# The node phase of a graph network kernel: batch norm applied after the transpose, node by node

## The chip, the cores and the metric

The kernel runs on one core of a Trainium2 chip. A core has a matrix engine (TensorE, PE in the profile), a vector engine (VectorE, DVE), a scalar engine (ScalarE, ACT), a general engine (GpSimd, POOL) and a queue engine for transfers (SyncE, SP); each goes through its own list of instructions in order and waits for the others on semaphores. TensorE reads SBUF and writes PSUM. What counts is the time on the device in microseconds; lower is better.

## The reference

Two layers over a graph with N = 3125 nodes of F = 64 features and E = 103125 directed edges (`dst` is sorted).

```python
h = maximum(layernorm(x), 0)
# layer 0
total = batch_norm(concat(h[src], h[dst], edge_attr) @ W_full + b_full, bn1_g, bn1_b)
filter, core = split(total, 2)
atom_update = segment_sum(sigmoid(filter) * softplus(core), dst)
mu, var = atom_update.mean(0), atom_update.var(0)            # over the nodes, one of each per feature
y = bn2_g * (atom_update - mu) * rsqrt(var + 1e-5) + bn2_b
x = x + softplus(h + y)
# layer 1
h = maximum(layernorm(x), 0)
deg = segment_sum(1, dst); dis = where(deg > 0, rsqrt(max(deg, 1)), 0)
out = segment_sum((h @ W)[src] * dis[src] * dis[dst], dst) + b
x = x + out
```

## The kernel before, in words

The kernel is a chain of blocks, each with a program for every engine. Gathering and the edge matmuls of layer 0 take most of the time (to about 1160 us), then the messages are formed and summed over windows of destinations into `agg`; that ends at about 1367 us. `agg` lies feature-major in SBUF: 64 partitions hold the 64 features, a 65th (row F) the degree, and a node is a column, so that the sums over the nodes which batch norm wants run along a partition. What follows wants the nodes on the partitions: block t of 128 nodes at `[:, t, :]`, in HI = 25 blocks.

The node phase is the last block of the program (from L1036 on). It goes in four quarters of 7, 7, 7 and 4 blocks:

- VectorE takes the statistics of `agg` in seven pieces (L1190), aggregates them (L1192), and works out in a chain of one-column operations the scale and the shift of every feature (`ab[:, 0]`, `ab[:, 1]`; ScalarE gives the root, L1299). `step` makes it wait for each of them. It then writes two diagonal matrices, `by_scale` (L1197, with a 1 for the degree) and `by_shift` (L1200).
- TensorE waits for both (L1353). For each block it does two fp32 matmuls into PSUM: the block of `agg` as weights against `by_scale` (L1356), which transposes and scales in one, and a matrix of ones against `by_shift` (L1357), accumulated onto it, which adds the shift to every node. After each quarter it signals `v_ps`.
- VectorE waits for the two node-major loads (X2 is x, H2 is h; three transfers that SP issues at the start of the phase, L1118 to L1121), and adds H2 to each quarter as it arrives (L1207), copies the degree out (L1208) and clips the sum of the quarter before (L1212) for ScalarE's Exp and Ln (L1304, L1306).
- The row maximum of the degrees goes through TensorE (L1360) into `ps_row`, to decide which of two paths the rest takes. Then come x + softplus (L1220, L1223), the second layer norm (L1226 to L1252), its split into three bf16 parts (L1255, L1258, L1320, L1323), and the products with the count matrix in six chunks of 512 nodes and a small one (L1375, L1381), each with its output matmuls (L1098, L1100). GpSimd has one large operation in between (L1156).
- ScalarE converts the counts of the first chunk in five pieces between its other work (L1294).

Nothing plans this order: it is the order of the code on each engine, and the semaphores. Banks: the four quarters lie in `bank_o` and `bank_hm`, which the products use later.

Of the kernel before, what the change touches and what calls it, by code (L numbers as in the profile page):

```python
# [26 lines left out]
P = 128  # L27
# [10 lines left out]
def build_gnn(nc, x, src, dst, edge_attr, w_full, b_full, bn1_g, bn1_b, bn2_g, bn2_b, w1, b1, x_blocks, out):  # L38
    fp32, i32, bf16, i16, u8 = (mybir.dt.float32, mybir.dt.int32, mybir.dt.bfloat16, mybir.dt.int16, mybir.dt.uint8)
    ALU, ACT, AX = mybir.AluOpType, mybir.ActivationFunctionType, mybir.AxisListType  # L40
# [84 lines left out]
    with ctx:  # L125
        def sb(name, shape, dt=fp32, scope=None):
            return (scope or ctx).enter_context(nc.sbuf_tensor(name, shape, dt))

        def psum(name, shape, scope):
            return scope.enter_context(nc.psum_tensor(name, shape, fp32))  # L130

        def sem(name):
            return ctx.enter_context(nc.semaphore(name))
# [902 lines left out]
        with ExitStack() as st:  # L1036
# [5 lines left out]
            DEG, ONES, ROOT, DIS, MEAN, SUM, RSTD, ROWS, SPARE = range(9)  # L1042
            ab = sb("ab", [F + 1, 2], fp32, st)
            mv2 = sb("mv2", [F, 6], fp32, st)
            ones_f = sb("ones_f", [F, P], fp32, st)
            by_scale, by_shift = sb("by_scale", [F + 1, F + 1], fp32, st), sb("by_shift", [F, F + 1], fp32, st)
            deg_max, few = sb("deg_max", [P, 2], fp32, st), sb("few", [1, 1], i32, st)
# [16 lines left out]
            ps_l = [psum(f"ps_l{k}", [F, 512], st) for k in range(2)]  # L1064
            ps_row = psum("ps_row", [1, P], st)
            banks_v = [bank_o[0], bank_o[1], bank_hm[0], bank_hm[1]]
# [7 lines left out]

            pad_set, ones_set2 = sem("pad_set"), sem("ones_set2")
            nodes_in, small, rstd2, exp2_r = sem("nodes_in"), sem("small"), sem("rstd2"), sem("exp2_r")
# [38 lines left out]
            with nc.Block() as block:  # L1115
# [59 lines left out]
                def _(v):  # L1175
# [11 lines left out]

                    nc.vector.memset(ab[:, 0:1], 1.0)
                    for k in range(NSTAT):
# [5 lines left out]
                    step(nc.vector.reciprocal(mv2[:, 4:5], mv2[:, 3:4]))  # L1195
                    step(nc.vector.tensor_tensor(ab[0:F, 0:1], mv2[:, 4:5], gb2[:, 0:1], ALU.mult))
                    nc.vector.tensor_scalar(by_scale[:, :], ident[0:F + 1, 0:F + 1], ab[:, 0:1], None, ALU.mult).then_inc(diag, 1)  # L1197
                    step(nc.vector.tensor_tensor(mv2[:, 5:6], mv2[:, 0:1], ab[0:F, 0:1], ALU.mult))
                    step(nc.vector.tensor_tensor(ab[0:F, 1:2], gb2[:, 1:2], mv2[:, 5:6], ALU.subtract))
                    nc.vector.tensor_scalar(by_shift[:, :], ident[0:F, 0:F + 1], ab[0:F, 1:2], None, ALU.mult).then_inc(diag, 1)  # L1200
                    v.wait_ge(nodes_in, 48)

                    for q in range(len(quarters) + 1):
                        if q < len(quarters):
                            t0, t1 = quarters[q]
                            v.wait_ge(v_ps, q + 1)
                            nc.vector.tensor_tensor(T1[:, t0:t1, :], ps_v[q][:, :, 0:F], H2[:, t0:t1, :], ALU.add).then_inc(node_r, 1)  # L1207
                            nc.vector.tensor_copy(nrow[:, DEG, t0:t1], ps_v[q][:, :, F]).then_inc(deg_r, 1)  # L1208
                        if q >= 1:
                            t0, t1 = quarters[q - 1]  # L1210
                            v.wait_ge(node_r, q)
                            nc.vector.tensor_scalar(T2[:, t0:t1, :], T1[:, t0:t1, :], CAP, None, ALU.min).then_inc(low_r, 1)  # L1212
# [11 lines left out]
                    for h, (t0, t1) in enumerate(halves2):  # L1224
                        v.wait_ge(x1_r, h + 1)
                        nc.vector.reduce_sum(nrow[:, SUM, t0:t1], X2[:, t0:t1, :], axis=AX.X).then_inc(sum_r, 1)  # L1226
                    v.wait_ge(row_ps, 1)
                    step(nc.vector.tensor_reduce(deg_max[0:1, 1:2], ps_row[:, :], axis=AX.X, op=ALU.max))
                    step(nc.vector.tensor_scalar(few[:, :], deg_max[0:1, 1:2], 255.5, None, ALU.is_lt))
# [60 lines left out]
                def _(a):  # L1290
# [16 lines left out]
                    a.preload_act_table_set("sqrt_and_others")  # L1307
                    a.wait_ge(small, 8)
                    nc.scalar.activation(nrow[:, ROOT, :], nrow[:, ONES, :], ACT.Sqrt).then_inc(dis_r, 1)
# [39 lines left out]
                def _(pe):  # L1349
                    pe.sem_inc(rows_used, 2)  # L1350
                    sums.start_tensor(pe)
                    pe.wait_ge(ones_set2, 1)
                    pe.wait_ge(diag, 2)  # L1353
                    for q, (t0, t1) in enumerate(quarters):
                        for t in range(t0, t1):
                            nc.tensor.matmul(ps_v[q][:, t - t0, :], agg[:, t * P:(t + 1) * P], by_scale[:, :], start=True, stop=False)  # L1356
                            last = nc.tensor.matmul(ps_v[q][:, t - t0, :], ones_f[:, :], by_shift[:, :], start=False, stop=True)  # L1357
                        last.then_inc(v_ps, 1)
                    pe.wait_ge(row_r, 1)
                    nc.tensor.transpose(ps_row[:, :], deg_max[:, 0:1], ident[:, :]).then_inc(row_ps, 1)  # L1360

# [67 lines left out]
```

## Time and profile before

| | us |
|---|---|
| median of 3 runs | 1514.9 (1510.78 to 1517.59) |
| the profiled execution | 1522.31 |
| its span | 1520.5 |
| TensorE busy | 1299.3 (85%) |
| VectorE busy | 998.5 (66%) |
| ScalarE busy | 649.3 (43%) |
| GpSimd busy | 988.2 (65%) |

The shares are averages over the whole program; the node phase begins at 1369.9 us and has its own limits, so they say little of it. A row of the trace gives a start and a duration in microseconds counted from the span's start. "x24" means that so many like instructions are merged in the row. Matmul ends are modelled. The column PEclk is the clock that TensorE was granted, as a share of 2.4 GHz. In brackets behind a row stands how long the engine had been idle before it and which instruction ended that.

### The profile page before, as it was taken

To read this page: it belongs to the slowest core of one execution; us is meant where nothing else is said; L and a number is where in the kernel's file an instruction comes from. 1 tells how busy PE (TensorE), PEld (TensorE's weight loads), DVE (VectorE), ACT (ScalarE), POOL (GpSimd) and SP (SyncE) were. 2 spreads that over 40 slices of the span, in tenths; PEclk is the share of its full clock that TensorE was granted. 3 is DMA by queue.
4 is the path that set the end of the run, shared out by engine and by line. 5 is a ranking of instruction groups with operands and counts; after the bars stand their busy time and mean duration, and the time that the engine had idled before them with its cause. 6 is when DMAs were issued, how large, how long until landed. Compare 5 with 4: busy or idle time off the path is not lost. (4 is left out here: it accounts for less than half of the span.)

```text
span 1520.5 us, 27684 instructions
## 1 busy us (share of the span) xinstructions
PE 1299.3 (85%) x5885; PEld 630.4 (41%) x5891; DVE 998.5 (66%) x3220; ACT 649.3 (43%) x951; POOL 988.2 (65%) x878
## 2 busy tenths in 40 slices
PE   1389999999999999989998999999973588887498
PEld 1333333333334333333333333333321578876255
DVE  7147777677677677767775777677755588982621
ACT  0124434344343343333443334343332999943642
POOL 5177777777777777777777777777750699970000
PEclk9999999999999999999999999899995799995699
DMA  1345555555455455555554555455534788801000
GB/s 56 99 98 134 136 129 125 133 119 138 121 130 138 114 139 132 125 126 124 135 137 112 130 126 136 123 126 135 127 93 183 306 291 319 307 16 44 1 7 15
DMA packets 248314, 197.06 MB, mean 130 GB/s; under 512 B 188657, under 2 KB 195504, under 8 KB 241865
## 3 DMA queue, kind: packets, MB, share of 16 engines
q1 hardware_dynamic: 193321, 116.96, 27.4%
q10 hardware_dynamic: 29088, 52.97, 11.2%
q0 software_dynamic: 25856, 26.53, 10.1%
q8 instruction: 25, 0.41, 0.1%
q14 instruction: 24, 0.20, 0.0%
HBM read 140.16 MB, written 56.99 MB: 130 GB/s over the span
## 5 line engine op out<-in xcount | busy, mean ns | idle before, releaser
L450 POOL DMA_INDIRECT Z<-h_tab,idx x808 | 804.1, 995 | 276.7 <-issue 253.8
L596 PE MATMUL ps_tot<-hot_t,B_win 64*128 64x512 f32 x404 | 388.1, 1092 | 0.0
L484 DVE TENSOR_SCALAR hot_key<-iota_key,key 128x800 bf16<-128x800 int16 x808 | 359.4, 445 | 0.0
L633 PE MATMUL ps_cnt<-hot_key,hot_lo 128*128 128x416 bf16 (+1 forms) x1616 | 335.2, 367 | 0.0
L633 PEld LDWEIGHTS ps_cnt<-hot_key,hot_lo 128*128 128x128 bf16 x1616 | 163.4, 106 | 304.3 <-issue 219.6
L556 ACT ACTIVATE ZT<-ps_z 128x512 f32<-128x512 f32 x202 | 109.8, 595 | 380.3 <-PE ps_z L603 362.6
L608 PE MATMUL ps_tot<-ZT,w_edge 128*128 128x512 f32 x404 | 205.1, 631 | 40.2 <-ACT ZT L556 38.1
L511 DVE BATCH_NORM_STATS2 stats<-tot 128x512 f32 (+1 forms) x200 | 138.6, 693 | 127.8 <-ACT tot L571 124.9
L483 DVE TENSOR_SCALAR hot_lo<-iota_lo,lo_f 128x128 bf16<-128x128 int16 x808 | 221.0, 273 | 2.2
L571 ACT ACTIVATE tot<-ps_tot 128x512 f32<-128x512 f32 x202 | 120.6, 597 | 236.7 <-PE ps_tot L596 236.7
L563 ACT ACTIVATE count<-ps_cnt 128x416 f32 (+1 forms) x404 | 183.6, 509 | 77.7 <-DVE ps_cnt L496 62.0
L496 DVE TENSOR_TENSOR ps_cnt<-ps_cnt,count 128x13 f32<-128x13 f32 (+1 forms) x404 | 58.8, 183 | 190.7 <-ACT count L563 97.4
L990 POOL TENSOR_TENSOR ring<-ring 128x1024 f32<-128x1024 f32 (+1 forms) x51 | 158.6, 3143 | 27.2 <-ACT ring L953 21.6
L596 PEld LDWEIGHTS ps_tot<-hot_t,B_win 64*128 64x128 f32 x404 | 71.1, 195 | 217.1 <-issue 217.1
L603 PE MATMUL ps_z<-ident,Z 128*128 128x128 f32 x808 | 107.5, 277 | 59.0 <-DMA Z<-h_tab,idx 58.9
L603 PEld LDWEIGHTS ps_z<-ident,Z 128*128 128x128 f32 x808 | 94.3, 142 | 73.5 <-issue 49.8
L608 PEld LDWEIGHTS ps_tot<-ZT,w_edge 128*128 128x128 f32 x404 | 69.9, 193 | 113.8 <-issue 113.0
L1016 PE MATMUL ps_s<-hot,msg 128*65 128x64 f32 x1616 | 104.6, 223 | 14.0 <-issue 10.9
L1016 PEld LDWEIGHTS ps_s<-hot,msg 128*65 128x65 f32 x1616 | 100.2, 139 | 21.7 <-issue 17.4
L515 DVE TENSOR_SCALAR hot_t<-d_row,base_p 64x1024 f32<-64x1024 int32 x101 | 74.3, 736 | 43.2 <-DMA d_row<-in_dst 32.3
L896 DVE TENSOR_TENSOR hot<-iota_w,rel_all 128x1024 f32<-128x1024 f32 (+1 forms) x51 | 83.6, 1640 | 0.0
L1005 PE MATMUL ps_m<-ident,ring 128*128 128x128 f32 x404 | 55.1, 280 | 26.9 <-POOL ring L990 26.6
(175 smaller groups left out, 821.1 us busy)
## 6 DMA issues: line engine op xcount, KB each, us to landing
total_d<-tot ACTq DMA_DIRECT2D x202, 256.0 KB
ring<-total_d SPq DMA_DIRECT2D x50, 1024.0 KB, 5.2
Z<-in_edge_attr SPq DMA_DIRECT2D x201, 128.0 KB
d_row<-in_dst SPq DMA_DIRECT2D x100, 256.0 KB
Z<-h_tab,idx POOLq DMA_INDIRECT x808
B_win<-b_tab SPq DMA_DIRECT2D x101, 32.0 KB
idx<-in_src SPq DMA_DIRECT2D x100, 4.0 KB
dst_at<-in_dst SPq DMA_DIRECT2D x100, 4.0 KB
```

What stands on the lines that cost most here:

```text
L450: pool.indirect_dma_start(Z[:, u, s, 0:F], None, h_tab[:, :], bass.IndirectOffsetOnAxis(ap=idx[:, u, s:s + 1], axis=0)).then_inc(gathered[ ...
L483: nc.vector.tensor_scalar(hot_lo[:, h, s, :], iota_lo[:, :], lo_f[:, u, 4 * h + s:4 * h + s + 1], None, ALU.is_equal)
L484: done = nc.vector.tensor_scalar(hot_key[:, h, s, :], iota_key[:, :], key[:, u, 1, 4 * h + s:4 * h + s + 1], None, ALU.is_equal)
L511: nc.vector.bn_stats(stats[:, 2 * g + h, :], half).then_inc(tot_bn, 1)
L563: last = nc.scalar.activation(count[:, a0:b0, ds(first, WINH)], ps_cnt[h][k][:, :, :], ACT.Copy)
L571: nc.scalar.activation(tot[:, u, h * HALF:(h + 1) * HALF], ps_tot[h][:, :], ACT.Copy).then_inc(tot_sb, 1)
L596: return nc.tensor.matmul(ps_tot[h][:, :], B_win[:, place, :], edges, start=False, stop=stop)
L603: last = nc.tensor.transpose(ps_z[h][:, s * P:(s + 1) * P], Z[:, u, 4 * h + s, :], ident[:, :])
L608: nc.tensor.matmul(ps_tot[h][:, :], w_edge[:, :], ZT[:, h, :], start=True, stop=False).then_inc(zt_used, 1)
L633: last = nc.tensor.matmul(ps_cnt[h][k][:, :, :], hot_lo[:, h, s, :], hot_key[:, h, s, a0 * WINH:b0 * WINH], start=(s == 0), stop=(s == 3))
L990: nc.gpsimd.tensor_tensor(ring[:, r, 0, 0:nu, :], ring[:, r, 0, 0:nu, :], ring[:, r, 1, 0:nu, :], ALU.mult).then_inc(msg_t_r, 1)
L1016: done = nc.tensor.matmul(ps_s[2 * b + u][:, :], msg[:, 2 * b + u, s, :], hot2[:, b, u, s, :], start=(s == 0), stop=(s == SLOTS - 1))
```

## The change

The transposes no longer carry scale and shift. TensorE transposes the raw sums, before it waits for the diagonals. The two diagonals are side by side in one tile `diags` (64 x 2 x 64), and one matmul of a 64 x 128 matrix of ones against it puts scale and shift of every feature on all 128 partitions, in `ps_row`, which grows to 128 x 128. VectorE copies that to SBUF (`affine_bc`), and then for each quarter multiplies the transposed sums by the scale, adds the shift to H2 in place, waits for both and adds the two. The small chain has one `step` more, so ScalarE's wait for the ninth, and the maximum of the degrees now waits for the second signal on `row_ps`.

```diff
-            ab = sb("ab", [F + 1, 2], fp32, st)
+            ab = sb("ab", [F, 2], fp32, st)
-            by_scale, by_shift = sb("by_scale", [F + 1, F + 1], fp32, st), sb("by_shift", [F, F + 1], fp32, st)
+            diags, affine_bc = sb("diags", [F, 2, F], fp32, st), sb("affine_bc", [P, 2, F], fp32, st)
-            ps_row = psum("ps_row", [1, P], st)
+            ps_row = psum("ps_row", [P, 2 * F], st)
+            ps_bc = ps_row
...
-                    nc.vector.memset(ab[:, 0:1], 1.0)
...
-                    nc.vector.tensor_scalar(by_scale[:, :], ident[0:F + 1, 0:F + 1], ab[:, 0:1], None, ALU.mult).then_inc(diag, 1)
+                    nc.vector.tensor_scalar(diags[:, 0, :], ident[0:F, 0:F], ab[:, 0:1], None, ALU.mult).then_inc(diag, 1)
...
-                    nc.vector.tensor_scalar(by_shift[:, :], ident[0:F, 0:F + 1], ab[0:F, 1:2], None, ALU.mult).then_inc(diag, 1)
+                    nc.vector.tensor_scalar(diags[:, 1, :], ident[0:F, 0:F], ab[:, 1:2], None, ALU.mult).then_inc(diag, 1)
+                    v.wait_ge(row_ps, 1)
+                    step(nc.vector.tensor_copy(affine_bc[:, :, :], ps_bc[:, :].rearrange("p (k f) -> p k f", k=2)))
                     v.wait_ge(nodes_in, 48)
...
                             v.wait_ge(v_ps, q + 1)
-                            nc.vector.tensor_tensor(T1[:, t0:t1, :], ps_v[q][:, :, 0:F], H2[:, t0:t1, :], ALU.add).then_inc(node_r, 1)
+                            per_feature = [affine_bc[:, k, :].unsqueeze(1).to_broadcast([P, t1 - t0, F]) for k in range(2)]
+                            nc.vector.tensor_tensor(T1[:, t0:t1, :], ps_v[q][:, :, 0:F], per_feature[0], ALU.mult).then_inc(scaled_r, 1)
+                            nc.vector.tensor_tensor(H2[:, t0:t1, :], H2[:, t0:t1, :], per_feature[1], ALU.add).then_inc(scaled_r, 1)
+                            v.wait_ge(scaled_r, 2 * q + 2)
+                            nc.vector.tensor_tensor(T1[:, t0:t1, :], T1[:, t0:t1, :], H2[:, t0:t1, :], ALU.add).then_inc(node_r, 1)
...
                     sums.start_tensor(pe)
+                    for q, (t0, t1) in enumerate(quarters):
+                        for t in range(t0, t1):
+                            last = nc.tensor.transpose(ps_v[q][:, t - t0, :], agg[:, t * P:(t + 1) * P], ident[0:F + 1, 0:F + 1])
+                        last.then_inc(v_ps, 1)
                     pe.wait_ge(ones_set2, 1)
                     pe.wait_ge(diag, 2)
-                    for q, (t0, t1) in enumerate(quarters):
-                        for t in range(t0, t1):
-                            nc.tensor.matmul(ps_v[q][:, t - t0, :], agg[:, t * P:(t + 1) * P], by_scale[:, :], start=True, stop=False)
-                            last = nc.tensor.matmul(ps_v[q][:, t - t0, :], ones_f[:, :], by_shift[:, :], start=False, stop=True)
-                        last.then_inc(v_ps, 1)
+                    nc.tensor.matmul(ps_bc[:, :], ones_f[:, :], diags[:, :, :].rearrange("p k f -> p (k f)"), start=True, stop=True).then_inc(row_ps, 1)
                     pe.wait_ge(row_r, 1)
-                    nc.tensor.transpose(ps_row[:, :], deg_max[:, 0:1], ident[:, :]).then_inc(row_ps, 1)
+                    nc.tensor.transpose(ps_row[0:1, :], deg_max[:, 0:1], ident[:, :]).then_inc(row_ps, 1)
```

## Rows read from the trace of the kernel before

**Rows 1.** The chain that ended last, from 1360 us: shares by line, then two pieces.
```profile
by line: PE bank_hm L1375 22.4%; PE ps_l L1381 21.2%; PE bank_o L1098 5.5%; PE bank_o L1100 5.4%; PE bank_o L1356 5.4%; PE bank_o L1357 5.4%; PE bank_hm L1357 4.2%; ACT cnt_b L1294 4.2%; PE bank_hm L1356 4.2%; issue 1.3%; DVE T L1252 1.2%; 
...
1377.31 0.66 PE bank_o L1356 x2
...
1408.22 0.42 DVE T L1207
```

**Rows 2.** Timeline of VectorE: start, duration, line, operation, output and input with sizes.
```profile
1370.20 3.77 DVE L1190 BATCH_NORM_STATS2 stats<-agg 64x6 f32<-64x446 f32 x7
...
1376.92 0.25 DVE L1200 TENSOR_SCALAR by_shift<-ident,ab 64x65 f32<-64x65 f32 x1
1386.10 0.62 DVE L1207 TENSOR_TENSOR T<-bank_o,H 128x448 f32<-128x448 f32 x1 [8.94 <-PE bank_o L1357]
1386.64 0.15 DVE L1208 COPY nrow<-bank_o 128x7 f32<-128x7 f32 x1
...
1408.63 0.58 DVE L1212 TENSOR_SCALAR T<-T 128x448 f32<-128x448 f32 x2
```

**Rows 3.** Timeline of TensorE in the node phase.
```profile
1377.90 0.69 PE L1357 MATMUL bank_o<-by_shift,ones_f 64*128 64x65 f32 x2
...
1409.65 0.37 PE L1360 MATMUL ps_row<-ident,deg_max 128*1 128x128 f32 x1 [1.47 <-DVE deg_max L1216]
```

**Rows 4.** Line L1357 by itself: count, duration min/median/max in ns, first and last start.
```profile
L1357 PE MATMUL bank_o<-by_shift,ones_f x28: 414/444/473, 1377.9 to 1394.2; 64*128 64x65 f32 x28
```

**Rows 5.** Windows: us, busy of PE, PEld, DVE, ACT, POOL, PEclk, DMA share, GB/s.
```profile
1170.00:1172.00 2.00, 0.98 (x4) 0.93 (x4) 0.66 (x7) 0.00 (x0) 0.00 (x0) 0.50 1.01 426
...
1192.00:1194.00 2.00, 1.94 (x8) 1.55 (x8) 0.70 (x2) 2.00 (x2) 2.00 (x1) 0.50 0.00 0
...
1377.50:1378.00 0.50, 0.50 (x3) 0.38 (x3) 0.00 (x0) 0.50 (x1) 0.00 (x0) 0.50 0.00 0
...
1380.00:1385.00 5.00, 5.00 (x18) 4.05 (x18) 0.00 (x0) 0.00 (x0) 0.00 (x0) 0.50 0.00 0
...
1430.00:1435.00 5.00, 5.00 (x22) 2.07 (x21) 2.62 (x1) 3.93 (x2) 0.00 (x0) 0.91 0.00 0
...
1455.00:1460.00 5.00, 5.00 (x17) 1.94 (x16) 3.41 (x2) 2.58 (x1) 0.00 (x0) 0.67 0.12 26
```

**Rows 6.** Single lines of earlier phases: durations min/median/max in ns.
```profile
L1005 PE MATMUL ps_m<-ident,ring x404: 272/273/476, 1192.0 to 1362.3; 128*128 128x128 f32 x135
...
L733 PE MATMUL twice<-aff,pick x4: 346/353/353, 1170.6 to 1171.2; 128*128 128x3 f32 x4
...
L889 DVE COPY msg<-ps_m x101: 673/677/692, 1193.1 to 1364.5; 128x512 f32<-128x512 f32 x101
```

**Rows 7.** Timeline of TensorE in those earlier phases.
```profile
1170.56 0.98 PE L733 MATMUL twice<-aff,pick 128*128 128x3 f32 x4 [11.44 <-DVE aff L701]
...
1192.02 1.94 PE L1005 MATMUL ps_m<-ident,ring 128*128 128x128 f32 x8 [18.80 <-POOL ring L990]
...
1197.62 1.04 PE L1005 MATMUL ps_m<-ident,ring 128*128 128x128 f32 x8
```

**Rows 8.** Groups by line and shape, VectorE, 1369 to 1428: busy us, mean ns.
```profile
L1236 DVE TENSOR_TENSOR T<-X,nrow 128x896 f32<-128x896 f32 x1 | 1.1, 1093 | 0.0
...
L1223 DVE TENSOR_TENSOR X<-X,T 128x896 f32<-128x896 f32 x1 | 1.1, 1084 | 0.0
```

**Rows 9.** Timeline of ScalarE.
```profile
1377.21 2.34 ACT L1294 ACTIVATE cnt_b<-count 128x2560 bf16<-128x2560 uint8 x1
1395.68 0.58 ACT L1304 ACTIVATE T<-T 128x448 f32<-128x448 f32 x1 [16.14 <-DVE T L1212]
```

**Rows 10.** The chain again, in the product phase.
```profile
1427.95 6.83 PE bank_hm L1375 x24
...
1440.45 5.34 PE bank_hm L1375 x24
...
1454.37 7.03 PE bank_hm L1375 x24
```

## What the change will do: the prediction on record

> **What bounds the kernel now.** I read three views in this order: the chain that ended last, to learn which engine each stretch of the end hangs on; the timelines of VectorE and TensorE in the node phase, to see who waits; and the clock by window. The chain [rows 1] holds, from 1360 us to the end, the shares of the two node-phase lines: L1356 and L1357 with 5.4 + 5.4 + 4.2 + 4.2 = 19.2% of 160 us, 30.8 us. It enters TensorE at 1377.31 and leaves it for VectorE at 1408.22, without a gap: in these 30.9 us the end of the program waits for 50 small fp32 matmuls. The timelines agree: VectorE has nothing between L1200 at 1376.92 and the first add at 1386.10, and after it only one short burst per quarter [rows 2]; TensorE shows each matmul as two instructions, pair after pair (x2, [rows 3]); L1357 has 28 of them for the first two quarters, 14 blocks [rows 4], so 100 in all for 25 blocks x 2 matmuls, and 30.9 / 100 is a step of 0.309 us each. All of it is at the lower clock level, 0.50, or 1.2 GHz [rows 5]. Before that, from 1370.2 to 1377.3, TensorE has nothing while VectorE takes the statistics [rows 2], though the sums that it will transpose were complete before the phase began.
>
> **What the change takes away.** The 50 matmuls, 30.9 us on the path: from 1377.31 to 1408.22 [rows 1]. Also one memset of 0.06 us on VectorE; I count nothing for it.
>
> **What it moves.** 25 transposes take the place of the scaling matmuls and go ahead of the wait for the diagonals, so they can start when the phase does, at about 1370.2. A transpose is one instruction here, not two: the 404 of L1005 (101 groups x 4) are 404 records [rows 6]. Eight in a row at 0.50 clock take 1.94 us, and the last one lasts 0.48 at most, so the step is (1.94 - 0.48) / 7 = 0.21 us [rows 5 to 7]. 25 x 0.21 = 5.3 us, ending at 1375.5. The diagonals are ready at 1377.2, so there is 1.7 us to spare and the price is nothing. What hides them is bn_stats and the small chain behind it (3.77 us and then 3 us, [rows 2]). Bounds: at the upper level eight take 1.04 us, a step of 0.11 and 2.7 us in all; if a transpose took the 0.309 of today's instructions it would be 7.7 us, ending at 1377.9, 0.6 us late. I take 0.21, the same operation at the same clock, although its operands are wider (128 moving columns for 65).
>
> **What it adds on TensorE.** One fp32 matmul, 64 x 128 weights and 128 moving columns, at 1377.31 where L1356 begins now. It is two instructions, as the others are. With 3 moving columns and the same clock, four take 0.98 with 0.35 for the last, a step of (0.98 - 0.35) / 3 = 0.21 us [rows 5 to 7]; with 65 it is 0.309. That is 1.6 ns a column, and 0.41 for 128. The second has to run to its end, 0.54 (the median of 0.444 of today's, [rows 4], plus 63 columns). Together 0.95 us; VectorE reads 0.03 later, at 1378.29. Bounds: 0.37, a single transpose of 128 columns (L1360, [rows 3]), and 1.4, twice today's pair.
>
> **What it adds on VectorE.** First the copy of 128x128 out of PSUM. 512 elements take 0.677 [rows 6] and 7 take 0.154 (0.15, [rows 2]), so 128 take 0.28; with the semaphore that follows, the loop starts at 1378.60. Bounds 0.15 and 0.68. Then, per quarter of 448 elements, one add becomes three operations. The multiply reads PSUM as the present add does: 0.62 long, and the next instruction starts 0.54 after it [rows 2]. The shift add is as long: two-source operations in SBUF of 896 take 1.08 [rows 8], and from 448 at 0.62 that is a slope of 1.03 ns per element for both kinds. A repeated operand costs nothing visible: L1236 with one takes 1.093 and L1223 without one 1.084 [rows 8]. The third waits for both, so it starts 0.62 + 0.03 after the second. It occupies 0.54; the degree copy 0.07; the minimum of the quarter before 0.30. So quarter 0: 0.54 + 0.65 + 0.54 + 0.07 = 1.80; quarters 1 and 2: 2.10 each; the last, of 256 elements and so 0.19 to 0.2 less per operation, 0.35 + 0.45 + 0.35 + 0.07 = 1.22 up to the minimum of quarter 2. Sum 7.22 us; this minimum starts at 1385.82, where it starts at 1408.63 now [rows 2]. **The gain is 22.8 us.** Bounds: if every operation cost its full length with no overlap, 12 more gaps of 0.08, 1 us more; if the two-source operations went at the pace of the minimum, which has one source and steps by 0.30 (0.58 for two, the second of 256 elements and 0.28, [rows 2]), 9 x 0.24 and 3 x 0.15, 2.6 us less. I take the rows of the same kind.
>
> The Trainium skill says, in "VectorE: DVE Perf Modes", under "The DRAIN you can't avoid", that the next operation does not start until the pipe of the one before is empty. The rows say otherwise for independent neighbours: L1208 starts 0.54 us after L1207 began, which lasts 0.62 [rows 2]. By that page of the Trainium skill the loop would be about 0.8 us longer and the gain 22.0; by the rows it is 22.8.
>
> **What is late next.** The input loads, X2 and H2: they are issued as the phase starts, and nothing is moved any more in the half microsecond from 1377.5 [rows 5], 1.1 us before the loop needs them. A signal two microseconds behind the last byte, which no row shows, would cost 0.9; I count none. ScalarE: its third conversion ends at 1379.55, and the first exponential now comes at about 1382.6; each quarter is 0.58 + 0.58 in steps of 1.2 us, less than VectorE's 2.1 per quarter, so it keeps up [rows 9]. The last quarters follow in the same pattern as now, minimum of quarter 2 to ScalarE at once. From there every wait is as it was: degree chain, table load, POOL's sum behind x1, and the products at 1427.95 [rows 10], which all move up together. The second use of ps_row lies behind VectorE's copy in program order and comes microseconds later. TensorE's new order puts nothing behind the diagonals that was ahead of them, except the degree transpose, which has its own later wait.
>
> **Sum.** The profiled execution took 1522.3 us (span 1520.5, 1.8 around it): 1522.3 - 22.8 = 1499.5. It lies 7.4 above the median of the runs, 1514.9. The stretch in question has no reason to differ in those, so I take the same gain off: 1492.1.
>
> **The rivals.**
> 1. *The transposes are not hidden.* If fp32 data makes each of them two instructions at today's pace, 25 x 0.617 = 15.4 us, end at 1385.6, with the broadcast matmul and the loop behind them: 8.3 us later than forecast, gain 14.5, time 1500.4. For it: same shape and same type as today's matmuls. Against it: one record for each fp32 transpose at L1005 [rows 6].
> 2. *The clock of the product phase suffers, and the kernel gets slower.* TensorE will be nearly idle where it now works for 30.9 us. The products begin at 0.50, and are lifted to 1.00 at about 1430.9 (a mean of 0.91 from 1430 to 1435, [rows 5]). The cost of a stretch at the lower level: the products at 1454.37 take 7.03 instead of 5.34, with a mean clock of 0.67 over 5 us, which is 3.3 us at half clock [rows 5, 10]: 1.7 us lost, one half of it. If the lift never came, the 85 us from 1431 on would take up to 85 more: 1492 + 85 = 1577. It decides once 22.8 us of full-speed work run at half clock, a quarter of those 85. For it: the clock does depend on what TensorE has done. Against it: the 30.9 us of matmuls which go did not lift the clock either, it was 0.50 throughout and 0.50 when the products began, after an idling that stays as it is, from the degree transpose at 1409.65 [rows 3] on.
> 3. *A milder form inside the forecast:* the dip near 1455 comes with the small output matmuls between two chunks. Whether one falls there may change with the shift: none (1.7 us better) to three more (5 worse).
>
> **Chances and range.** Forecast, gain near 22.8: 0.90. Rival 1: 0.06. Rival 2: 0.04, of which 0.01 ends near the old time. A measurement of this kernel tells no change from about 0.5%, 7.6 us; faster 0.96, same 0.01, slower 0.03. The range: terms of the sum, from 3.3 better (matmul 0.6, copy 0.1, loop 2.6) to about 4 worse (transposes 0.6, matmul 0.5, copy 0.4, loop 1, loads 1); clock dips, 1.7 better to 5 worse, not all at once; and the runs of before spread from 1510.8 to 1517.6, some 3.5 to each side. That makes 1485 to 1500, and leaves out most of rival 1.
>
> **What would show it.** Right: 25 transpose records before 1376; one pair of about 0.94 us behind the diagonals; VectorE without a wait from the copy to the third quarter, a loop of 7 to 8 us; the products starting near 1405 with a first batch of 6.8 us again; the waits of VectorE for TensorE ahead of L1207 gone. Wrong: 50 transpose records, the broadcast matmul starting later than 0.1 us after the diagonals, a pause ahead of the loop for the loads, multiplies longer than 0.65, or a clock of 0.5 beyond the first 4 us of the products.

## The result, and the profile after

| | before | changed |
|---|---|---|
| median, first comparison (4 runs each) | 1515.47 us (1510.78 to 1517.59) | 1496.24 us (1490.77 to 1498.72) |
| ratio, 95% interval | | 0.987 [0.984, 0.991] |
| second comparison (11 and 5 runs) | 1519.73 us (1514.65 to 1525.85) | 1494.98 us (1492.82 to 1498.5) |
| ratio, 95% interval | | 0.984 [0.982, 0.987] |
| span of the profiled execution | 1520.5 | 1489.0 |
| first bn_stats to first product | 57.75 | 34.79 |
| first product to the end | 92.55 | 92.76 |

The change makes the kernel faster, by 19 us (1.3%) in the first comparison and 25 (1.6%) in the second; both intervals are clear of 1. The two spans differ by 31.5 us, and that is not the effect of the change: the statistics begin at 1370.20 in one [rows 2] and at 1361.45 in the other, with the same code ahead of them. In the profiles of this study that moment lies anywhere from 1360.1 to 1373.9 us. So I read the effect inside the phase: 57.75 - 34.79 = 22.96 us, with 0.2 given back behind it.

TensorE in the phase of the changed kernel (timeline; L1360 are the transposes, L1364 the broadcast matmul, L1381 the first products); it answers to [rows 3]:

```profile
1361.57 1.05 PE L1360 MATMUL bank_o<-ident,agg 65*128 65x65 f32 x14 [3.62 <-PEq L852]
1362.46 1.30 PE L1360 MATMUL bank_hm<-ident,agg 65*128 65x65 f32 x11
1368.60 0.77 PE L1364 MATMUL ps_row<-diags,ones_f 64*128 64x128 f32 x2 [4.84 <-DVE diags L1200]
1377.94 0.37 PE L1366 MATMUL ps_row<-ident,deg_max 128*1 128x128 f32 x1 [8.58 <-DVE deg_max L1222]
1396.24 7.27 PE L1381 MATMUL bank_hm<-cnt_b,G_hm 128*128 128x512 bf16 x24 [17.92 <-ACT G_hm L1329]
```

Twenty-five transposes are 25 records. They are over 2.2 us after the first of them began; 4.8 us later the diagonals come. What took 30.9 us is down to one pair of instructions.

VectorE in the same stretch (timeline), to be held against [rows 2]:

```profile
1361.45 3.77 DVE L1190 BATCH_NORM_STATS2 stats<-agg 64x6 f32<-64x446 f32 x7 [3.14 <-PEq L852]
...
1367.29 0.15 DVE L1195 RECIPROCAL mv<-mv 64x1 f32<-64x1 f32 x1 [1.52 <-ACT mv L1305]
...
1368.20 0.25 DVE L1200 TENSOR_SCALAR diags<-ident,ab 64x64 f32<-64x64 f32 x1
1369.40 0.29 DVE L1202 COPY affine_bc<-ps_row 128x128 f32<-128x128 f32 x1 [0.95 <-PE ps_row L1364]
1369.72 0.62 DVE L1210 TENSOR_TENSOR T<-bank_o,affine_bc 128x448 f32<-128x448 f32 x1
1370.27 0.61 DVE L1211 TENSOR_TENSOR H<-H,affine_bc 128x448 f32<-128x448 f32 x1
1370.91 0.62 DVE L1213 TENSOR_TENSOR T<-T,H 128x448 f32<-128x448 f32 x1
...
1376.92 0.58 DVE L1218 TENSOR_SCALAR T<-T 128x448 f32<-128x448 f32 x2
```

No idle time is noted from the copy on. The loop, from the first multiply to the minimum of the third quarter, takes 7.20 us. In this stretch the bound has gone from TensorE to VectorE. Two waits are left ahead of the loop: 0.95 us for the broadcast, and 1.52 us for ScalarE's root, which was there before the change too (1.49 us). ScalarE comes to the root only when its second conversion is over (timeline of ScalarE):

```profile
1362.53 4.56 ACT L1300 ACTIVATE cnt_b<-count 128x2560 bf16<-128x2560 uint8 x2
1367.00 0.19 ACT L1305 ACTIVATE mv<-mv 64x1 f32<-64x1 f32 x1
```

No run here moves that conversion behind the root.

The clock (windows: us, busy of PE, PEld, DVE, ACT, POOL, PEclk, DMA share, GB/s), which belongs to [rows 5]:

```profile
1361.50:1362.50 1.00, 0.93 (x15) 0.96 (x16) 1.00 (x2) 1.00 (x1) 0.01 (x1) 1.00 0.59 104
1362.50:1363.00 0.50, 0.50 (x8) 0.50 (x7) 0.50 (x2) 0.49 (x2) 0.00 (x0) 0.57 0.48 128
...
1399.00:1400.00 1.00, 1.00 (x3) 0.29 (x2) 1.00 (x1) 1.00 (x1) 0.00 (x0) 0.50 0.00 0
1400.00:1402.00 2.00, 2.00 (x10) 0.91 (x9) 0.91 (x1) 2.00 (x1) 0.00 (x0) 0.97 0.00 0
```

The first half of the transposes still caught the upper level, left over from the phase before; in the second profile of the changed kernel it was 0.50 from their start. The products begin at 0.50 and get 1.00 after 3.9 us, where it was 3.0 before [rows 5, 10].

### The profile page after: what moved, and what is told of

It is laid out like the page before. It is cut to its first block and busy times, and to the rows that moved or that the text cites. A ratio compares the mean times of both kernels' runs of the same rounds, so it can differ in the third digit from the quotient of the medians.

```text
span 1489.0 us, 27546 instructions
## 1 busy us (share of the span) xinstructions
PE 1264.5 (85%) x5812; PEld 606.7 (41%) x5818; DVE 1009.9 (68%) x3228; ACT 649.6 (44%) x951; POOL 981.5 (66%) x878
## 5 line engine op out<-in xcount | busy, mean ns | idle before, releaser
L633 PE MATMUL ps_cnt<-hot_key,hot_lo 128*128 128x416 bf16 (+1 forms) x1616 | 326.0, 360 | 0.0
L483 DVE TENSOR_SCALAR hot_lo<-iota_lo,lo_f 128x128 bf16<-128x128 int16 x808 | 218.0, 270 | 2.2
L1016 PEld LDWEIGHTS ps_s<-hot,msg 128*65 128x65 f32 x1616 | 100.9, 140 | 27.8 <-issue 22.8
L896 DVE TENSOR_TENSOR hot<-iota_w,rel_all 128x1024 f32<-128x1024 f32 (+1 forms) x51 | 87.4, 1713 | 0.0
L889 DVE COPY msg<-ps_m 128x512 f32<-128x512 f32 x101 | 64.5, 676 | 15.0 <-PE ps_m L1005 15.0
```

The lines of the kernel that those rows point to most:

```text
L483: nc.vector.tensor_scalar(hot_lo[:, h, s, :], iota_lo[:, :], lo_f[:, u, 4 * h + s:4 * h + s + 1], None, ALU.is_equal)
L633: last = nc.tensor.matmul(ps_cnt[h][k][:, :, :], hot_lo[:, h, s, :], hot_key[:, h, s, a0 * WINH:b0 * WINH], start=(s == 0), stop=(s == 3))
L1016: done = nc.tensor.matmul(ps_s[2 * b + u][:, :], msg[:, 2 * b + u, s, :], hot2[:, b, u, s, :], start=(s == 0), stop=(s == SLOTS - 1))
```

## The experiments

The phase time below is always from the first bn_stats to the first product in the profiled execution. It is free of the run-to-run shift of what lies ahead; it was 34.79 in the changed kernel's first profile and 34.78 in its second. In e6, whose edit lies only on TensorE while it waits, it was 34.62, so a difference of 0.2 us says nothing. e3 to e9 have one execution each; their whole times, 1490 to 1513 us, carry the shift of the phase's start and are not compared.

**e1: half of the matmuls left out of the kernel before.**

```diff
-  nc.tensor.matmul(ps_v[q][:, t - t0, :], agg[:, t * P:(t + 1) * P], by_scale[:, :], start=True, stop=False)
-  last = nc.tensor.matmul(ps_v[q][:, t - t0, :], ones_f[:, :], by_shift[:, :], start=False, stop=True)
+  last = nc.tensor.matmul(ps_v[q][:, t - t0, :], agg[:, t * P:(t + 1) * P], by_scale[:, :], start=True, stop=True)
```

> The kernel before with its 25 shift matmuls left out (the shift is then missing from the result; the scaling matmuls, the diagonals and the fused add stay). My theory: the node phase waited for TensorE alone, 100 instructions at 0.309 us, so half of them gone takes 25 x 0.617 = 15.4 us off the path. From the first bn_stats to the first product it was 57.75 us; I expect 42.3 us, and the whole 15 us shorter (0.990). Rival: the number of matmuls does not set the pace (waits of VectorE or ScalarE behind them would appear instead), then clearly less than 12 us. A second rival, that the clock moves: with half the work the level stays at 0.50 by my theory; if it rose, the phase would be shorter than 40 us.

Phase 37.78 us, 19.97 less; ratio 0.983 [0.978, 0.987]. That is under the 40 us which I had set as the sign of a risen clock, but the clock did not rise (windows; 0.50 from 1370 to 1390):

```profile
1378.00:1382.00 4.00, 4.00 (x21) 4.00 (x20) 1.30 (x5) 0.44 (x1) 0.00 (x0) 0.50 0.00 0
```

The path is TensorE's, as expected, but half of the matmuls were worth 65% of the time. The rows (timeline of TensorE) show why: 28 instructions in 6.2 us, 0.21 each and not 0.309.

```profile
1374.28 6.21 PE L1356 MATMUL bank_o<-by_scale,agg 65*128 65x65 f32 x28 [10.62 <-DVE by_shift L1200]
1380.29 4.90 PE L1356 MATMUL bank_hm<-by_scale,agg 65*128 65x65 f32 x22
```

A matmul by itself takes 0.42 us. In alternation with the other kind each took 0.617. That became a question of its own (e5, e8).

**e2: the move alone undone.** The block of transposes stands behind the broadcast matmul.

```diff
-  (transposes, then) pe.wait_ge(diag, 2); nc.tensor.matmul(ps_bc, ...)
+  pe.wait_ge(diag, 2); nc.tensor.matmul(ps_bc, ...); (then the transposes)
```

> The changed kernel with the move alone undone: the 25 transposes of the raw sums come behind the broadcast matmul instead of ahead of the wait for the diagonals. In the changed kernel they step by 0.065 us while the clock is still 1.00 and by 0.09 at 0.50; all will now run at 0.50. Theory A (cheap transposes): 7 of them take about 0.8 us from the end of the broadcast matmul, of which 0.3 lies beside the copy; every later quarter is ready long before VectorE asks. From the first bn_stats to the first product 34.8 becomes 35.2 to 35.5 us: the early place was worth half a microsecond, and the gain is from the transposes being cheap. Theory B (the step of 0.21 us of my prediction holds at this clock): 7 take 1.5 us, the quarters come every 1.5 us, 36.0 us. Theory C (the early place matters as such): several us more.

Phase 35.52 us, 0.73 more; ratio to before 0.985 [0.980, 0.990]. All at 0.50 clock, the transposes step by 0.11 us, and VectorE waits for the first quarter alone:

```profile
1373.15 1.78 PE L1363 MATMUL bank_o<-ident,agg 65*128 65x65 f32 x14
...
1374.32 0.62 DVE L1210 TENSOR_TENSOR T<-bank_o,affine_bc 128x448 f32<-128x448 f32 x1 [0.76 <-PE bank_o L1363]
```

Of the 23 us, the early place holds 0.7. The rest comes from transposes that are one cheap instruction each, whether they are hidden or not. (Theory A, 0.02 us beyond its range; the step at 0.50 is 0.11, not the 0.09 of the expectation.) From the first product to the end this profile took 94.6 us, 1.8 more than the changed kernel's; e6 below says what that is.

**e3: VectorE's loop made longer.**

```diff
+  nc.vector.tensor_tensor(T2[:, t0:t1, :], ps_v[q][:, :, 0:F], per_feature[0], ALU.mult).then_inc(extra_r, 1)
...
```

> The changed kernel with one more multiply per quarter on VectorE, of the same shape, out of PSUM, into a tile that is overwritten later; the result is unchanged. If VectorE bounds the phase now, each costs its step: 3 x 0.54 + 0.35 = 2.0 us, and 34.8 us from the first bn_stats to the first product become 36.8. If ScalarE or the loads bound it, less than 1 us.

Phase 36.71 us, 1.92 more, where 2.0 were worked out. VectorE's operations are on the path one for one.

**e4: the shift given to GpSimd**, with VectorE's multiply one quarter ahead.

```diff
-  nc.vector.tensor_tensor(H2[:, t0:t1, :], H2[:, t0:t1, :], per_feature[1], ALU.add)
+  nc.gpsimd.tensor_tensor(H2[:, t0:t1, :], H2[:, t0:t1, :], per_feature(1, t0, t1), ALU.add)   # beside VectorE
...
```

> The changed kernel with the four additions of the shift to H2 moved to the idle GpSimd, and VectorE multiplying one quarter ahead. Theory A (the engines work side by side): VectorE's loop falls from 7.2 us to 4.8, while GpSimd needs about 1.0 us per quarter (1600 elements took 3.56), which is under VectorE's 1.45; 34.8 becomes 32.4 us. Theory B (the two hinder each other): in the kernel before, a one-element operation of two SBUF sources (L1230) took 1.46 us and ended in the instant in which GpSimd's sum (L1156, 3.56 us) ended, so a VectorE operation with two SBUF sources waits for a running GpSimd one. Then the adds of VectorE wait for the later quarters of GpSimd, 3.6 to 4 us in all, and the gain is under 1 us or none.

Phase 34.64 us: 0.15 less for four operations taken away, which is within the 0.2 that says nothing. VectorE's loop fell from 7.20 to 6.69 us only (4.8 by theory A). The timeline shows where it goes. VectorE's add of two SBUF sources, 0.62 long elsewhere, takes 1.46; even the one-source minimum takes 0.84 for 0.38. The multiply out of PSUM, at 1384.99 and beside GpSimd too, keeps its 0.61.

```profile
1382.29 4.75 POOL L1161 TENSOR_TENSOR H<-H,affine_bc 128x448 f32<-128x448 f32 x4 [8.33 <-DVE affine_bc L1209]
1383.53 1.46 DVE L1225 TENSOR_TENSOR T<-T,H 128x448 f32<-128x448 f32 x1 [0.20 <-POOL H L1161]
...
1385.52 0.94 DVE L1225 TENSOR_TENSOR T<-T,H 128x448 f32<-128x448 f32 x1
...
1386.46 0.84 DVE L1230 TENSOR_SCALAR T<-T 128x448 f32<-128x448 f32 x1
```

**e5: four series of small fp32 matmuls in TensorE's idle time.** Eight rounds each of: 65 rows alone (L1370); 65 rows and 64 accumulated onto them (L1372, L1373); 64 and 64 accumulated (L1375, L1376); 65 and 64 into two places (L1378, L1379).

```diff
+  matmul(bank_o[1][:, 0:F + 1], agg[:, block k], ident[0:F + 1, 0:F + 1], start=True, stop=True)     # series 1
+  the same with stop=False, then matmul(same place, ones_f, ident[0:F, 0:F + 1], start=False)        # series 2
+  the same pair with agg[0:F], ident[0:F, ...] in the first                                          # series 3
+  the pair of series 2, both start=True, stop=True, the second 128 columns further on                # series 4
```

> The changed kernel with four series of small fp32 matmuls on TensorE into an unused bank, in its idle stretch between the degree transpose and the products, 8 of each: (1) 65 rows of weights and 65 moving columns, alone; (2) the same, with one of 64 rows accumulated onto it, as the kernel before had; (3) the same pair with 64 rows in both; (4) 65 and 64 rows, but without accumulation, into two places. Leaving out the shift matmuls saved 20.0 us where 100 instructions at 0.309 us gave 15.4: alone, a matmul takes 0.416 us, in pairs 0.617. Theory A (a change in the number of rows costs time): series 1 steps by 0.416 us, 2 and 4 by 0.617, 3 by 0.416. Theory B (accumulation onto the matmul just before costs time): 1 and 4 by 0.416, 2 and 3 by 0.617. Theory C (a change of the moving tile or of the weights' source costs time): 2, 3 and 4 all at 0.617. It also tells whether such matmuls raise the clock: in the kernel before 31 us of them did not, so I expect 0.50 up to the products, and a first batch of products of 6.8 to 8 us as without them. The products start later by up to 2 us, if the series are not done by then.

```profile
1387.96 3.58 PE L1370 MATMUL bank_o<-ident,agg 65*128 65x65 f32 x16
...
1392.51 0.69 PE L1372 MATMUL bank_o<-ident,agg 65*128 65x65 f32 x2
1393.13 0.69 PE L1373 MATMUL bank_o<-ident,ones_f 64*128 64x65 f32 x2
...
1401.87 0.63 PE L1375 MATMUL bank_o<-ident,agg 64*128 64x65 f32 x2
1402.29 0.63 PE L1376 MATMUL bank_o<-ident,ones_f 64*128 64x65 f32 x2
...
1408.59 0.69 PE L1379 MATMUL bank_o<-ident,ones_f 64*128 64x65 f32 x2
1409.20 0.69 PE L1378 MATMUL bank_o<-ident,agg 65*128 65x65 f32 x2
```

By the starts the steps per matmul are 0.42 (series 1: 3.58 less the tail, over 8), 0.62, 0.42 and 0.62. Theory A: accumulation costs nothing; a change between 65 and 64 rows costs 0.19 us each time. Theory C is out too: in series 3 the weights change their source each time and it costs nothing. In all these windows, 28 us of uninterrupted work from 1388 to 1416, the clock stayed at 0.50, and the first batch of products took 7.25 us. They did start 12 us late, not the 2 us of the expectation: the four series come to 30 us. I had counted the pairs as single matmuls, an error of mine in the layout that does not touch the steps.

**e8: equal rows in the kernel before.**

```diff
-  ones_f = sb("ones_f", [F, P], fp32, st); by_shift = sb("by_shift", [F, F + 1], fp32, st)
+  ones_f = sb("ones_f", [F + 1, P], fp32, st); by_shift = sb("by_shift", [F + 1, F + 1], fp32, st)
+  nc.vector.memset(ab[:, 1:2], 0.0)      # so that the 65th row of by_shift is zero
...
```

> The kernel before with one thing changed: its shift matmuls get a 65th row (ones in the weights, zero in the diagonal), so that scaling and shift matmuls have the same number of rows; their number and the result stay. The four series gave 0.617 us per matmul where 65 and 64 rows alternate and 0.427 where they don't, with or without accumulation. Theory: 50 x 0.19 = 9.5 us less, from the first bn_stats to the first product 48.3 us instead of 57.75. Rival (a series in an idle bank isn't the phase: there the quarters' handing over or the accumulation costs the time): 55 us or more.

Phase 48.49 us, 9.26 less than 57.75, by a 65th row of zeros (9.5 expected). The instructions follow each other in steps of 0.213:

```profile
1378.73 0.63 PE L1357 MATMUL bank_o<-by_scale,agg 65*128 65x65 f32 x2
1379.16 0.63 PE L1358 MATMUL bank_o<-by_shift,ones_f 65*128 65x65 f32 x2
```

So 40% of what the change gained (9.3 of 23) was the price of alternating rows. The rest is the price of the 50 matmuls as such, less what the change adds on VectorE.

**e6: TensorE kept busy ahead of the products.**

```diff
...
+  pe.wait_ge(dev_r, 2)
+  for k in range(40):
+      nc.tensor.transpose(bank_o[1][:, 0:P], ident[:, :], ident[:, :])
```

> The changed kernel with 40 fp32 transposes of 128x128 into an unused bank, in the idle stretch of TensorE just ahead of the products (from the second deviation of the layer norm on, 8.6 us ahead of them). Rows of the kernel before show the clock rise at about 1195.5 us when only such transposes had run. Theory A (the first products are slow because TensorE idled): the products start at a clock of 1.00, the first batch takes 5.3 us instead of 6.8 to 7.3, so 1.5 to 2 us less from the first product to the end, and the phase ahead of it stays at 34.8 us. Theory B (transposes do not count as activity): the first batch is as before and nothing is gained.

Phase 34.62 us; from the first product to the end 89.1 us instead of 92.76. 1.9 of the 3.7 us are the first batch:

```profile
1390.83 7.08 PE L1371 MATMUL bank_o<-ident 128*128 128x128 f32 x40 [9.50 <-DVE T L1242]
1399.10 5.34 PE L1386 MATMUL bank_hm<-cnt_b,G_hm 128*128 128x512 bf16 x24 [1.19 <-ACT G_hm L1329]
```

The other 1.7 us are a later dip of the clock, a batch of 7.03 as in [rows 10], which this execution did not have. The dips are not scattered at random. In every profile whose products began at 0.50 there is one drop back to 0.50 ahead of the fall at the very end, always as a chunk's products begin, and the longer the first batch took, the later the chunk (chain of each run; 5.34 is a batch at 1.00):

| first batch, us | in | drop at the start of chunk |
|---|---|---|
| 6.83 | before | third |
| 6.98, 6.99, 7.09, 7.15 | e4, e3, e9, e8 | fourth |
| 7.25, 7.27, 7.37 | e5, changed, e1 | fifth |
| 7.48 | changed, second profile | sixth |
| 8.03, 8.12 | e2, e7 | seventh, the small one |
| 5.34 | e10 | fifth |
| 5.34 | e6, e11 | none |

Up to the sixth chunk a drop lasts 3.4 us and costs 1.7. In the small last chunk the clock does not come back, and the last output matmuls step by 0.62 us instead of 0.36: with the longer first batch that makes the 94.6 us from the first product to the end in e2 and e7. What ties the drop to the first batch was not tried. Since e10, with the same 40 transposes, has a drop again, only the 1.9 us are shown to be e6's doing.

**e7: GpSimd's large sum moved to where VectorE idles.**

```diff
+  pool.wait_ge(cvt_v, 1)    # behind VectorE's conversion, ahead of the sum, in the branch of the products
   nc.gpsimd.tensor_tensor(H2, X2, b1_bc broadcast, ALU.add)
...
```

> The changed kernel with GpSimd's one large sum (x + bias, 3.56 us) moved from behind x1 to the time in which VectorE is idle during the first products. VectorE's one-element product of two SBUF operands took 1.46 us beside it, where such operations take 0.15, and ended with it. Theory A (a VectorE operation with two SBUF sources waits while GpSimd's runs): the phase from the first bn_stats to the first product falls by 1.3 us to 33.5. Theory B (1.46 us is what this operation costs): no change.

Phase 33.45 us, 1.34 less, as theory A had it. In this profile that was lost again behind it: 94.6 us from the first product to the end, 1.9 more than the changed kernel, for a first batch of 8.12 and a last chunk at 0.50 (windows of e7):

```profile
1478.00:1484.00 6.00, 6.00 (x35) 5.00 (x33) 0.12 (x1) 0.21 (x1) 0.00 (x0) 0.50 0.11 25
```

Changed kernel first, then e7, the same one-element operation:

```profile
1384.19 1.46 DVE L1236 TENSOR_TENSOR counted_i<-few,fits_i 1x1 int32<-1x1 int32 x1
```

```profile
1382.84 0.15 DVE L1239 TENSOR_TENSOR counted_i<-few,fits_i 1x1 int32<-1x1 int32 x1
```

**e9: scale and shift ahead of the transposes, feature-major.**

```diff
+  for t0, t1 in quarters:
+      cols = agg[0:F, t0 * P:t1 * P]
+      nc.vector.tensor_scalar(cols, cols, ab[:, 0:1], ab[:, 1:2], ALU.mult, ALU.add).then_inc(scaled_r, 1)
...
+  pe.wait_ge(scaled_r, q + 1)      # ahead of the transposes of quarter q; no diagonals, no broadcast, no copy
...
-  (multiply, shift add and add of the changed kernel)
+  nc.vector.tensor_tensor(T1[:, t0:t1, :], ps_v[q][:, :, 0:F], H2[:, t0:t1, :], ALU.add).then_inc(node_r, 1)
```

> Another way to the same result: VectorE applies scale and shift to agg in place, feature-major, where both are one number per partition and one instruction does both with one source (896 columns, 0.53 us by the step of 0.30 for 448); TensorE then transposes each quarter (25 x 0.11 us at half clock), and VectorE has a single add per quarter again. No diagonals, no broadcast matmul, no copy. Theory: scale and shift ready at 6.7 us from the first bn_stats; four scalings 1.9 us; transposes of the quarters follow 0.8 us apart; the adds run from 8.7 on in steps of 0.91; ScalarE with 1.2 us per quarter becomes the bound and ends 3 us earlier than in the changed kernel. From the first bn_stats to the first product 31.7 us instead of 34.8. Rival: the transposes, which now wait for the scaling and run at 0.50, are what VectorE waits for (0.21 us each, 1.5 us a quarter), then 34 us or more.

Phase 31.68 us, 3.1 less than the changed kernel. The phase is what was forecast (31.7), though not every term is. The four scalings took longer than I had put them (2.51 us for 1.9). They lie on the path: VectorE's first add comes only behind the fourth, 9.0 us after the first bn_stats where I had 8.7, and ScalarE's first Exp waits for VectorE. Something else made up for these 0.3 us; it was not singled out. From its second Exp on ScalarE is the bound, as foreseen, and has no idle time (timeline).

```profile
1370.92 2.51 DVE L1201 TENSOR_SCALAR agg<-agg,ab 64x896 f32<-64x896 f32 x4
1371.72 1.78 PE L1356 MATMUL bank_o<-ident,agg 65*128 65x65 f32 x14 [10.88 <-DVE agg L1201]
...
1374.98 0.58 ACT L1305 ACTIVATE T<-T 128x448 f32<-128x448 f32 x1 [1.26 <-DVE T L1213]
1375.59 0.58 ACT L1307 ACTIVATE T<-T 128x448 f32<-128x448 f32 x1
1376.07 0.56 ACT L1305 ACTIVATE T<-T 128x448 f32<-128x448 f32 x1
```

**The changed kernel again, and two combinations**, timed together on one chip.

> The changed kernel as it is, timed against the kernel before in five rounds, as the base for the next two. By the phase in the traces (57.75 against 34.79 us, and 92.6 against 92.8 from there to the end) it should be 22.8 us shorter, a ratio of 0.985.

Ratio 0.984 [0.982, 0.987]: 23.8 us of 1519.7, between 19.9 and 27.7; the 22.8 of the prediction lies inside. The first comparison gives 13.8 to 24.9, and 22.8 lies inside that too.

> The three edits that gained, together: scale and shift applied to agg feature-major ahead of the transposes, TensorE kept busy by 40 transposes ahead of the products, and GpSimd's sum moved into VectorE's idle time. If they add up, the phase is 31.7 - 1.3 = 30.4 us and the stretch from the first product to the end 89.1 us (92.8 in the changed kernel): 8 us less than the changed kernel, a ratio of 0.980 to the kernel before. Rival: ScalarE, which is the bound behind the adds in e9, or a clock dip elsewhere takes some of it back, then 0.983.

e10 is e9 with e6 and e7. Median 1488.33 us, ratio 0.981 [0.978, 0.983]; phase 30.21 us (30.4 added up); from the first product to the end 91.1 us, with one dip (7.03) that I had not counted. The intervals of e10 and of the changed kernel overlap; the gain of e10 over it rests on the traces, 4.6 us in the phase and about 2 in the first batch.

> e10 with equal numbers of rows in the output matmuls too: lo_sb gets 128 rows, the upper 64 zero, so that L1101's matmuls have 128 rows like L1099's. They alternate between 128 and 64 rows now and take 0.363 us each at a clock of 1.00. If the cost of alternating is the same thing there, each falls to half of 0.427, 0.21 us: 50 x 0.15 = 7.5 us less from the first product to the end (89.1 becomes 81.6), a ratio of 0.975 to the kernel before. Rival (only a change between 64 and 65 rows, an odd one, costs): no change against e10.

```diff
-  lo_sb = sb("lo_sb", [F, 2, DST], fp32, st)
+  lo_sb = sb("lo_sb", [2 * F, 2, DST], fp32, st)      # upper half set to zero once, by GpSimd
-  last = nc.tensor.matmul(ps_o[c % 2][0:m, t, :], lo[:, t * P:t * P + m], W1[0:F, :], start=False, stop=True)
+  last = nc.tensor.matmul(ps_o[c % 2][0:m, t, :], lo[:, t * P:t * P + m], W1[:, :], start=False, stop=True)
...
```

Median 1481.03 us (1475.6 to 1489.16), ratio to before 0.976 [0.973, 0.979], which is clear of the changed kernel's interval. This is the fastest version. Phase 30.20; from the first product to the end 82.99, 8.1 less than e10, of which 1.7 is e10's dip and 6.4 the output matmuls (7.5 expected). From the start of the first output matmul of a chunk to the next chunk's products it was 1423.10 - 1419.96 = 3.14 us in the changed kernel and is 1416.07 - 1414.02 = 2.05 in e11. A matmul now steps by 0.22 us, not 0.21, and the first of a group by 0.27. TensorE in e11 (timeline):

```profile
1392.21 5.34 PE L1387 MATMUL bank_hm<-cnt_b,G_hm 128*128 128x512 bf16 x24 [2.18 <-ACT G_hm L1331]
...
1414.02 0.43 PE L1099 MATMUL bank_o<-W,hm_sb 128*128 128x64 f32 x2
1414.29 0.39 PE L1101 MATMUL bank_o<-W,lo_sb 128*128 128x64 f32 x2
1414.51 0.39 PE L1099 MATMUL bank_o<-W,hm_sb 128*128 128x64 f32 x2
...
1416.07 5.34 PE L1387 MATMUL bank_hm<-cnt_b,G_hm 128*128 128x512 bf16 x24
```

## Why the prediction was right

**The bound.** It said that the end waits for 50 matmuls, 30.9 us, and for nothing else from 1377.3 to 1408.2. e1 took half of them away, and the phase fell by 20 us, with TensorE still at work without a gap and VectorE waiting for it; e8 made the same 50 cheaper, and it fell by 9.3.

**The transposes.** Forecast: 0.21 us each, 5.3 in all, hidden. They are hidden, and cheaper: 0.065 at a clock of 1.00, 0.11 at 0.50. The row that I used was of 128 moving columns against 65 here. The bound below, 0.11, was one of that wider shape. By e2 it would have mattered little: without any cover they cost 0.7 us. Rival 1, two instructions each, is out: 25 records.

**The broadcast matmul.** Forecast 0.95 us to its end, measured 0.77, and VectorE reads at 1369.40, 0.80 us after its start. The mis-sized term is "1.6 ns a column", which went into both of its parts: I drew it through a point of 3 columns at 0.21 and one of 65 at 0.309, and the second was not dearer for its columns but for alternating with 64 rows. With 65 rows throughout 65 columns also step by 0.21 (e1, e8). The second instruction starts 0.35 us after the first, where I had 0.41, and lasts 0.42 where I had 0.54 (L1364 by itself):

```profile
L1364 PE MATMUL ps_row<-diags,ones_f x2: 419/483/547, 1368.6 to 1368.9; 64*128 64x128 f32 x2
```

**The copy and the loop.** Copy 0.29 (forecast 0.28); loop 7.20 (forecast 7.22). e3 confirms the price of one operation, 0.54 us. Independent neighbours do overlap: L1211 starts 0.55 us after L1210, which lasts 0.62. That bears out the rows against the rule of the Trainium skill ("VectorE: DVE Perf Modes", "The DRAIN you can't avoid"), by which, as I read it, the gain would have been 22.0; the phase lost 22.96. The section of the Trainium skill goes on that a next operation which is not held starts earlier, which I had passed over, and with that sentence the rows agree.

**The sum.** 22.8 forecast, 22.96 measured in the phase: the difference is the broadcast matmul's. The time of 1492.1 is 4.1 us below the first median and 2.9 below the second. I subtracted from a median of three runs, 1514.9; the kernel before stands at 1515.5 with a fourth, and at 1519.7 in the second comparison. The mechanism and its size held, the level wandered. The transposes, 5.3 us in the forecast and 2.2 measured, could be off by that much without harm only because they were hidden.

**The clock, rival 2.** Whether TensorE works on small fp32 matmuls or idles ahead of the products makes no difference that these profiles can tell: the first batch took 6.83 before and 7.37 and 7.15 in e1 and e8, which keep such matmuls, 7.27 and 7.48 after, and 7.25 in e5 right behind 30 us of such work; all profiles with products that began at 0.50 lie between 6.83 and 8.12. One sign that I had set as wrong did come: in the second profile of the changed kernel the clock stayed at 0.50 for 4.3 us of the products, not 4. Since e1 has 4.1 us, I do not put it down to the change. What I passed over is that the first 3 to 5.6 us at the lower level can be had back: with 128-column transposes ahead of the products (e6) the batch takes 5.34. Rival 3, the dips, stayed within the bounds set for it: one in each of before, after and after again, but in a chunk that goes with the first batch (e6).

**What is late next.** The loads were not: no wait is noted for them. ScalarE kept up, with 2.9, 0.9 and 0.3 us idle ahead of the first three Exps and none noted ahead of the fourth.

## What to carry to other kernels

Look at the row count of neighbouring small matmuls, not only at their number: padding the smaller one with rows of zeros can be cheaper than leaving it small (e8, e11). Apply a per-feature scale and shift where the features lie on the partitions, in one instruction with one source, and transpose the result; a transpose is half the instructions of an fp32 matmul. And read a change inside its phase: from one profile to the next the start of the phase moved by up to 13.8 us, more than half of the effect, for reasons that lie ahead of it. But look behind the phase too: e7's 1.3 us were lost again there to the clock.

## What the runs showed of the hardware

- fp32 matmuls whose weights have 65 and 64 rows in turn take 0.617 us each at a clock of 0.50, with equal rows 0.427; accumulation makes no difference (e5). With 128 and 64 rows in turn it is 0.363 us at 1.00, filled up to 128 and 128 it is 0.22, and the group of eight goes from 3.1 to 2.05 us (e11). What in TensorE costs this was not tried.
- While GpSimd runs a tensor_tensor, VectorE operations with two SBUF sources take longer: 1.46 us for 0.15 on one element (e7), 1.46 for 0.62 on 448 (e4). So does the minimum with one source, 0.84 for 0.38 (e4). The multiply out of PSUM does not (0.61, e4), nor does the row sum with one source, 1.87 us for two beside GpSimd's sum in the changed kernel and without it in e7.
- 28 us of back-to-back small fp32 matmuls (65 columns) left the clock at 0.50 (e5). Forty transposes of 128 columns raised it to 1.00 within 6 us (e6, windows):

```profile
1394.00:1396.00 2.00, 2.00 (x12) 2.00 (x11) 1.86 (x6) 0.48 (x1) 0.00 (x0) 0.50 0.00 0
1396.00:1398.00 2.00, 1.91 (x17) 1.67 (x15) 2.00 (x3) 1.47 (x3) 0.00 (x0) 1.00 0.00 0
```

  The Trainium skill says in "TensorE: Matmul & The Clock Gate", under "Part 4: PE-mode transpose", that transposes don't count as activity for the clock in the same way. These rows speak against it: nothing but transposes ran on TensorE between 1390.83 and 1397.9, each of them one record.
- Products that begin at 0.50 get 1.00 after 3.0 to 5.6 us, and the clock then drops once more, in a chunk that is the later the longer the first batch took (table at e6; one to two profiles of each kernel).
